# A hybrid transformer layer on one core: the eight superblocks of the banded attention, written out instead of looped

## The chip, the cores and the metric

One NeuronCore of a Trainium2 chip runs the whole kernel as one program. The metric is the device time of one execution in microseconds (us); of several runs the median is taken.

## The reference

The input is `x` of 2 x 2048 tokens with 128 features. Four layers add to it, each on a layer-normalised copy:

```python
x = x + attn_a(layernorm(x))   # banded attention, 16 heads of 64
x = x + ffn(layernorm(x))      # 8 experts, top 2, 128 -> 512 -> 128
x = x + attn_b(layernorm(x))   # full masked attention, one head of 128
x = x + ffn(layernorm(x))
```

In the banded attention queries and keys are rotated (RoPE), tokens are cut into blocks of 128, and a query block sees its own block of keys and the one before it, within a band of 128 positions; then softmax, values, and an output projection with a bias. In the feed-forward layer a router picks two of eight experts for each token.

## The kernel before, in words

The kernel is written engine by engine: each engine has its own instruction stream, and all order between streams comes from semaphores that are incremented and waited for by hand. The stages follow one another: load and first layer norm, banded attention (`window_stage`, L636), a short routing tail, the first expert layer, a layer norm, the full attention, the second expert layer.

The change touches only `window_stage`. The 4096 tokens are 32 tiles of 128, taken as `NSB` = 8 superblocks of four tiles. For each superblock the 16 heads are 8 chunks of two heads. In this text a **turn** is one superblock, `turn(sb, routed)`, and a **chunk** is one of its 8 pairs of heads, c = 0 to 7; each chunk has four steps, b = 0 to 3, one for each tile of queries. Per chunk and step the engines do this:

- TensorE (PE): scores for a step three ahead (L730), four transposes of probabilities for the step ahead (L740), values (L753); at b = 0 and 1 the query and key projection of the chunk two ahead (L700), at b = 2 its value projection (L718), at b = 3 the output projection of the chunk before (L773) and the transposes of the sums (L764).
- VectorE (DVE): mask, scale and running minimum of the scores in one pass (`maxima`, L923), the two swaps of RoPE (L932), the products with the cosine (L936), the bias of the values (L942), the reciprocal of the sums (L949), the normalisation (L955).
- ScalarE (ACT): exponentials with their sums (L842), and the copies out of PSUM (L850, L856, L862, L872).
- GpSimd (POOL): `unit` (L1096) for the chunk two ahead, that is copies of the last keys and values (L1100, L1103), the product with the sine (L1078) and the sum into Q or K (L1085), and between the two rotations `spread` (L1088), which broadcasts the reciprocals into `rb` (L1093) for PE's transposes at L764.
- SyncE (SP) writes zeros to a DRAM table during the first turns and has no part in the turns.

From turn 1 on (`routed`) each turn also routes the superblock before it for the first expert layer, spread over the chunks by hand: statistics at (c, b) = (1, 3), normalisation at (2, 3), logits at (3, 3), `order` at (4, 0), `choose` at (4, 3) on DVE (L473 to L484: four index searches, copies, a cast L479 and three products L480, L482, L484), `accumulate` at (5, 0), the count at (5, 2), `slots` at (5, 3). POOL scatters the rows by eight indirect DMAs (L534): two at c = 5, two at c = 6, four at c = 7. Two more things prepare the next superblock: ACT copies its high halves at (4, 2) (`high_x`, L866), and POOL subtracts them for the low halves at c = 5 (`low_x`, L1057). The last turn has no next superblock, so it has neither, and no projections in its last two chunks.

In every engine's stream turn 0 and turn 7 are written out with Python integers, and turns 1 to 6 are one loop body, run by that engine with its own counter (L832, L908, L1030, L1140). Where the superblock number is a register, each semaphore value and each address that depends on it is worked out by the engine's sequencer (rows of an engine with a q behind its name); with an integer it is a constant. The routing helpers know the difference: behind a wait on a register's value (`hold`, L377) and behind some links of a chain (`link`, L394) they put one more semaphore instruction that stands alone; with integers that is left out. `maxima` and others have their stand-alone instruction (L89) in both forms.

Of the kernel before, what the change touches and what calls it, by code (L numbers as in the profile page):

```python
# [18 lines left out]
NSB = TILES // SB_TILES  # L19
# [616 lines left out]
def window_stage(nc, sems, s, rt):  # L636
# [8 lines left out]
    with ExitStack() as ctx:  # L645
# [24 lines left out]
        def units(sb, c):  # L670

            u = CHUNKS * sb + c
            return u, u + 2, (c + 2) % CHUNKS, (sb if c + 2 < CHUNKS else sb + 1)
# [7 lines left out]
        def past_end(G):  # L681

            return isinstance(G, int) and G > LAST
# [4 lines left out]
        def whole(x):  # L688
            return x.rearrange("p a b c -> p (a b c)")
# [6 lines left out]
        def _(pe):  # L696
# [25 lines left out]
            def scores(c, b, u, G, first=False):  # L722
                if b == 0:
                    pe.wait_ge(S["q_rdy"], START + u + 1)
                    pe.wait_ge(S["k_rdy"], START + u + 1 + CHUNKS)
                for h in range(2):
                    if not first:
                        pe.wait_ge(S["max"], START + 2 * G - 1 + h)
                    r = slice(h * HD, (h + 1) * HD)
                    ins = nc.tensor.matmul(ps[:, h, 0:2 * P], Q[r, c % QBUF, b * P:(b + 1) * P],  # L730
                                           K[r, c, b * P:(b + 2) * P], start=True, stop=True)
                ins.then_inc(S["s"], 1)
# [60 lines left out]
            def turn(sb, routed):  # L793
                for c in range(CHUNKS):
                    u, v, vc, vsb = units(sb, c)
                    for b in range(SB_TILES):
                        G = SB_TILES * u + b
                        if routed and (c, b) in (LOGITS, COUNT):
                            for h in range(2):
                                pe.wait_ge(S["max"], START + 2 * G + 5 + h)  # L800
                            if (c, b) == LOGITS:
                                rt.logits(pe, sb - 1, few)
                            else:
                                rt.count(pe, sb - 1, few)
                        if b == 0:
                            scores(c, 3, u, G + 3)
                        elif not past_end(G + 3):
                            scores((c + 1) % CHUNKS, b - 1, u + 1, G + 3)
                        if routed and (c, b) == TURN:
                            pe.wait_ge(S["pt"], START + G + 1)  # L810
                            rt.turn(pe, sb - 1, whole(pt[:, b % 2, :, :, :]))
                        if routed and (c, b - 1) == TURN:
                            pe.wait_ge(rt.S["xs"], START + sb)
                        if not past_end(G + 1):
                            transposes((b + 1) % SB_TILES, G + 1)
                        if b == 0 and not ends(sb, c):
                            if vc == 0:
                                pe.wait_ge(S["xl"], START + vsb + 1)
                            project_q(v, vc, vsb)
                        if b == 1 and not ends(sb, c):  # L820
                            project_k(v, vc, vsb)
                        if b == 2 and not ends(sb, c):
                            if vc == 0:
                                pe.wait_ge(S["xs"], START + vsb + 1)
                            project_v(v, vc)
                        if b == 3:
                            project_out(u - 1, (c - 1) % CHUNKS, sb)
                            turn_sums(u, ends(sb, c))
                        values(c, b, u, G)

            turn(0, False)
            with pe.Fori(0, NSB - 2) as i:  # L832
                turn(i + 1, True)
            turn(NSB - 1, True)
            project_out(CHUNKS * NSB - 1, CHUNKS - 1, NSB - 1)

        @block.scalar
        def _(act):
            def probabilities(c, b, G):
                act.wait_ge(S["max"], START + 2 * G + 2)  # L840
                for h in range(2):
                    nc.scalar.activation(sc[:, b, h, :], sc[:, b, h, :], ACT.Exp, scale=-1.0,  # L842
                                         bias=mx[:, b, h:h + 1],
                                         accum_out=ls[:, c % 2, b, h:h + 1]).then_inc(S["p"], 1)

            def read_pt(b, G, first=False):
                act.wait_ge(S["t"], START + G + 1)
                if not first:
                    act.wait_ge(S["pv"], START + G - 1)
                nc.scalar.copy(pT[:, b % 2, :, :, :], pt[:, b % 2, :, :, :]).then_inc(S["pt"], 1)  # L850

            def read_q(v, c, v0=False):
                act.wait_ge(S["q_ps"], START + v + 1)
                if not v0:
                    act.wait_ge(S["q_rdy"], START + v)
                nc.scalar.activation(lin[:, 0, :], pj[:, :], ACT.Identity, bias=s.bq[:, c:c + 1]).then_inc(S["q_sb"], 1)  # L856

            def read_k(v, c, v0=False):
                act.wait_ge(S["k_ps"], START + v + 1)
                if not v0:  # L860
                    act.wait_ge(S["k_rdy"], START + v + CHUNKS)
                nc.scalar.activation(lin[:, 1, :], pj[:, :], ACT.Identity, bias=s.bk[:, c:c + 1]).then_inc(S["k_sb"], 1)  # L862

            def high_x(sb):

                nc.scalar.copy(xh[:, bass.ds(sb % 2, 1), :].rearrange("p o t -> p (o t)"),  # L866
                               s.xT[:, bass.ts(sb % NSB, SB)]).then_inc(S["xh"], 1)

            def read_sums(u):
                act.wait_ge(S["r"], START + u + 1 + CHUNKS)  # L870
                act.wait_ge(S["norm"], START + u + 1)
                nc.scalar.copy(rT[:, :], pj[:, :]).then_inc(S["r_sb"], 1)  # L872

            act.wait_ge(s.s_small, 16 * s.n_small)
            high_x(0)
            for v in range(2):
                read_q(v, v, v0=(v == 0))
                read_k(v, v, v0=(v == 0))
            probabilities(0, 0, 0)
            probabilities(0, 1, 1)  # L880
            read_pt(0, 0, first=True)
            def turn(sb, routed):
                for c in range(CHUNKS):
                    u, v, vc, vsb = units(sb, c)
                    for b in range(SB_TILES):
                        G = SB_TILES * u + b
                        if not past_end(G + 2):
                            probabilities((c + (b + 2) // SB_TILES) % CHUNKS, (b + 2) % SB_TILES, G + 2)
                        if routed and (c, b) == TURN:
                            rt.read(act, sb - 1, whole(pt[:, b % 2, :, :, :]))  # L890
                        if not past_end(G + 1):
                            read_pt((b + 1) % SB_TILES, G + 1)
                        if routed and (c, b) == ROOT:
                            rt.root(act, sb - 1)
                        if routed and (c, b) == EXPS:
                            rt.exponentials(act, sb - 1)
                        if b == 0 and not ends(sb, c):
                            read_q(v, vc)
                        if b == 1 and not ends(sb, c):
                            read_k(v, vc)  # L900
                        if b == 2 and c == 4 and not ends(sb, CHUNKS - 1):
                            act.wait_ge(S["k_ps"], START + CHUNKS * sb)
                            high_x(sb + 1)
                        if b == 3:
                            read_sums(u)

            turn(0, False)
            with act.Fori(0, NSB - 2) as i:  # L908
                turn(i + 1, True)
            turn(NSB - 1, True)  # L910

        @block.vector
        def _(dve):
# [112 lines left out]
                        if routed and (c, b) == (5, 3):  # L1026
                            rt.slots(dve, sb - 1)

            turn(0, False)
            with dve.Fori(0, NSB - 2) as i:  # L1030
                turn(i + 1, True)
            turn(NSB - 1, True)
            normalise(CHUNKS * NSB - 1, CHUNKS - 1)
            add_out(NSB)

# [13 lines left out]
        def _(pool):  # L1049
# [86 lines left out]
                    if ends(sb, c):  # L1136
                        spread(u, c)

            turn(0, False)
            with pool.Fori(0, NSB - 2) as i:  # L1140
                turn(i + 1, True)
            turn(NSB - 1, True)

# [694 lines left out]
```

## Time and profile before

| what | us |
|---|---|
| runs (3): lowest, median, highest | 1483.68, 1484.19, 1490.03 |
| profiled execution, first to last instruction (its span) | 1479.5 |
| median of the runs less that span | 4.7 |
| banded attention, PE's output projections of turn 0 (59.09) to the end of the last turn (about 784.7) | 725.6 |
| one looped turn (turns 2 to 5) | 93.4 to 93.5 |
| turn 0 (written out, without routing) | 86.9 |

The profile gives no other time for the profiled execution than its span; the difference to the median is what lies around it. How to read the rows below: stretches are in us from the span's start; a busy engine is one with an instruction of its own in it, so that the length of a stretch less PE's busy time is time in which PE stood. A chunk's stretch runs from the start of its own L773 to that of the next one; "turn" and "chunk" are counted by it. Granted clock 1.00 is TensorE at 2.4 GHz, 0.50 at 1.2 GHz.

### The profile page before, as it was taken

The page shows a single profiled execution, that of the slowest core. Times are in us where ns is not written, and L with a number is a line of the kernel's source. Part 1 is how long each engine was busy: PE and PEld are TensorE (multiplying, and loading weights), DVE is VectorE, ACT ScalarE, POOL GpSimd, SP SyncE. Part 2 cuts the span into 40 slices and gives each one's busy share as a digit, 9 for nine tenths or more (in the row PEclk, how much of TensorE's full clock was granted, in tenths as well). Part 3 has the DMA queues.
Part 4 walks back from the last instruction along what each step waited for, and adds up shares of the span by engine and source line. Part 5 has one row for each costly group of instructions (what it writes and reads, how often), then busy time and mean ns, then how long its engine had stood idle before and what let it go on. Part 6 is the DMA issues. An engine that isn't in the chain of part 4 may idle for free. (4 is left out here: it accounts for less than half of the span.)

```text
span 1479.5 us, 34018 instructions
## 1 busy us (share of the span) xinstructions
PE 1257.6 (85%) x9640; PEld 989.7 (67%) x9640; DVE 1055.1 (71%) x3646; ACT 901.5 (61%) x2287; POOL 770.8 (52%) x798
## 2 busy tenths in 40 slices
PE   3999999999999999999993899908988886359992
PEld 2677766777666776667672899904765665359992
DVE  7566787877878788787875576666886878636664
ACT  2677777777777777777873555405764665235550
POOL 3666667686676866867663366600022222526562
PEclk9899999999999999999996899958999989579996
DMA  8999991000000000000003222130000000122226
GB/s 258 208 213 204 209 202 31 1 16 0 4 12 1 16 1 4 12 1 11 5 10 134 68 75 72 48 114 1 1 16 15 15 15 15 37 55 74 71 68 171
DMA packets 129396, 91.94 MB, mean 62 GB/s; under 512 B 9115, under 2 KB 122030, under 8 KB 128992
## 3 DMA queue, kind: packets, MB, share of 16 engines
q1 hardware_dynamic: 118080, 71.84, 22.1%
q0 software_dynamic: 9248, 16.94, 3.4%
q10 hardware_dynamic: 1920, 1.60, 0.3%
q8 instruction: 42, 0.69, 0.2%
q14 instruction: 106, 0.87, 0.2%
HBM read 30.86 MB, written 61.64 MB: 63 GB/s over the span
## 5 line engine op out<-in xcount | busy, mean ns | idle before, releaser
L923 DVE CUSTOM_DVE_ANT_0 sc<-ps,mask 128x256 f32<-128x256 f32 x512 | 196.6, 421 | 154.4 <-PE ps L730 135.3
L842 ACT ACTIVATE sc<-sc,mx 128x256 f32<-128x256 f32 x512 | 255.0, 501 | 37.1 <-DVE mx L923 36.4
L1078 POOL TENSOR_TENSOR rot<-rot,sin 128x512 f32<-128x512 f32 x128 | 177.5, 1387 | 176.0 <-DVE rot L932 176.0
L1245 POOL DMA_INDIRECT yt<-yo,xt x160 | 166.6, 1041 | 143.0 <-DVE yo L1346 112.9
L534 POOL DMA_INDIRECT xg<-r_xw,r_slot x128 | 127.3, 995 | 171.2 <-DVE r_slot L511 131.2
L850 ACT COPY pT<-pt 128x512 f32<-128x512 f32 x256 | 149.5, 584 | 93.1 <-PE pt L740 84.6
L730 PE MATMUL ps<-K,Q 64*128 64x256 f32 x1024 | 190.7, 432 | 13.6 <-DVE mx L923 13.6
L1305 ACT ACTIVATE hT<-ph,b 128x256 f32<-128x256 f32 x320 | 125.4, 476 | 91.4 <-PE ph L1268 91.3
L740 PE MATMUL pt<-ident,sc 128*128 128x128 f32 x1024 | 168.5, 287 | 1.1 <-ACT sc L842 0.8
L753 PE MATMUL po<-pT,V 128*64 128x128 f32 x2048 | 168.8, 286 | 0.0
L740 PEld LDWEIGHTS pt<-ident,sc 128*128 128x128 f32 x1024 | 108.0, 141 | 84.3 <-issue 54.9
L1286 PE MATMUL py<-w2s,hT 128*128 128x128 f32 x1280 | 156.3, 275 | 1.0 <-ACT hT L1305 1.0
L1286 PEld LDWEIGHTS py<-w2s,hT 128*128 128x128 f32 x1280 | 150.0, 192 | 1.8 <-ACT hT L1305 1.8
L753 PEld LDWEIGHTS po<-pT,V 128*64 128x64 f32 x2048 | 106.9, 136 | 65.1 <-issue 33.6
L1268 PE MATMUL ph<-xh,w1s 128*128 128x256 f32 x640 | 137.7, 298 | 0.0
L730 PEld LDWEIGHTS ps<-K,Q 64*128 64x128 f32 x1024 | 86.0, 186 | 58.3 <-issue 36.3
L936 DVE TENSOR_TENSOR lin<-lin,cos 128x512 f32<-128x512 f32 x128 | 108.6, 849 | 0.0
L1268 PEld LDWEIGHTS ph<-xh,w1s 128*128 128x128 f32 x640 | 107.6, 195 | 0.0
L842 ACT ACTIVATION_READ_ACCUMULATOR sc<-sc,mx 128x1 f32 x512 | 97.5, 190 | 0.0
L1501 PEld LDWEIGHTS bpo<-bV,bpT 128*128 128x128 f32 x544 | 79.5, 210 | 24.9 <-issue 20.8
L932 DVE STREAM_SHUFFLE rot<-lin 128x512 f32<-128x512 f32 x128 | 94.1, 735 | 0.2
L1268 PE MATMUL ph<-xl,w1s 128*128 128x256 f32 x320 | 91.8, 287 | 0.0
(235 smaller groups left out, 2630.4 us busy)
## 6 DMA issues: line engine op xcount, KB each, us to landing
xg<-zeros SPq DMA_DIRECT2D x76, 520.0 KB, 9.6
xt<-xg SPq DMA_DIRECT2D x80, 130.0 KB, 2.1
got<-yt SPq DMA_DIRECT2D x32, 256.0 KB, 4.6
yt<-yo,xt POOLq DMA_INDIRECT x160, 2.3
xg<-r_xw,r_slot POOLq DMA_INDIRECT x128, 2.3
w<-in_w SPq DMA_DIRECT2D x1, 2048.0 KB, 8.2
out_x<-x SPq DMA_DIRECT2D x8, 256.0 KB, 4.4
x<-in_hidden SPq DMA_DIRECT2D x6, 256.0 KB, 8.3
```

The lines of the kernel that those rows point to most:

```text
L534: self.nc.gpsimd.indirect_dma_start(out=rows, out_offset=bass.IndirectOffsetOnAxis(ap=self.slot[:, self.buf(g), r, t:t + 1], axis=0), in_= ...
L730: ins = nc.tensor.matmul(ps[:, h, 0:2 * P], Q[r, c % QBUF, b * P:(b + 1) * P], K[r, c, b * P:(b + 2) * P], start=True, stop=True)
L740: ins = nc.tensor.transpose(pt[:, b % 2, h, kb, :], sc[:, b, h, kb * P:(kb + 1) * P], s.ident[:, :])
L753: ins = nc.tensor.matmul(po[h * HD:(h + 1) * HD, c % 2, b * P:(b + 1) * P], V[:, c, b + kb, h, :], pT[:, b % 2, h, kb, :], start=(kb == 0) ...
L842: nc.scalar.activation(sc[:, b, h, :], sc[:, b, h, :], ACT.Exp, scale=-1.0, bias=mx[:, b, h:h + 1], accum_out=ls[:, c % 2, b, h:h + 1]).th ...
L850: nc.scalar.copy(pT[:, b % 2, :, :, :], pt[:, b % 2, :, :, :]).then_inc(S["pt"], 1)
L923: nc.vector.tensor_tensor_reduce(sc[:, b, h, :], ps[:, h, 0:2 * P], (mask0 if b == 0 else mask)[:, :], -float(HD) ** -0.5, 3e38, ALU.add, ...
L1078: nc.gpsimd.tensor_tensor(rot[:, which, :], rot[:, which, :], s.sin[:, pos(sb)], ALU.mult).then_inc(S["pool"], 1)
L1245: nc.gpsimd.indirect_dma_start(out=s.yt, out_offset=bass.IndirectOffsetOnAxis(ap=xt[:, k, r, HID:HID + 1].bitcast(U32), axis=0), in_=yo[:, ...
L1268: ins = nc.tensor.matmul(ph[:, k % 2, i, :], w[a], x[:, k % 2, :], start=(n == 0), stop=(n == 2))
L1286: ins = nc.tensor.matmul(py[:, k % 2, r * P:(r + 1) * P], hT[:, k % 2, i, r * P:(r + 1) * P], w2s[:, k % 2, i, :], start=(i == 0), stop=(i ...
L1305: nc.scalar.activation(hT[:, k % 2, i, :], ph[:, k % 2, i, :], ACT.Gelu_apprx_tanh, bias=s.b1[:, bass.ds(e * HCHUNKS + i, 1)]).then_inc(S[ ...
```

## The change

All four compute engines call the same `turn` eight times from Python; the loop instruction is gone, and every `sb` is an integer. Nothing else is edited; the order of the work on each engine stays.

```diff
@@ tensor
-            turn(0, False)
-            with pe.Fori(0, NSB - 2) as i:
-                turn(i + 1, True)
-            turn(NSB - 1, True)
+            for sb in range(NSB):
+                turn(sb, sb > 0)
             project_out(CHUNKS * NSB - 1, CHUNKS - 1, NSB - 1)
@@ scalar, vector, gpsimd: the same edit
-            turn(0, False)
-            with act.Fori(0, NSB - 2) as i:
-                turn(i + 1, True)
-            turn(NSB - 1, True)
+            for sb in range(NSB):
+                turn(sb, sb > 0)
```

## Rows read from the trace of the kernel before

**Rows 1.** The page, busy time of each engine over the span

```profile
PE 1257.6 (85%) x9640; PEld 989.7 (67%) x9640; DVE 1055.1 (71%) x3646; ACT 901.5 (61%) x2287; POOL 770.8 (52%) x798
```

**Rows 2.** Windows, turns 0, 4: length; PE, PEld, DVE, ACT, POOL busy; clock; DMA

```profile
59.09:145.96 86.87, 86.87 (x722) 61.84 (x721) 56.38 (x203) 66.44 (x185) 57.41 (x60) 1.00 1.14 209
...
426.06:519.56 93.50, 90.76 (x738) 64.93 (x737) 73.12 (x253) 69.28 (x190) 66.05 (x69) 1.00 0.02 7
```

**Rows 3.** Windows, looped turn 4, behind the output projections of chunks 1, 3, 4

```profile
436.97:448.81 11.84, 11.27 (x93) 8.02 (x91) 10.69 (x37) 9.23 (x22) 8.05 (x9) 1.00 0.00 1
...
461.09:471.95 10.86, 10.86 (x92) 7.73 (x91) 8.18 (x34) 8.81 (x25) 5.55 (x8) 1.00 0.00 0
471.95:485.49 13.54, 12.12 (x97) 8.81 (x95) 11.94 (x47) 8.46 (x23) 8.55 (x10) 1.00 0.00 1
```

**Rows 4.** Windows, chunks 7 and 0: across the loop's edge, out of it

```profile
601.15:623.88 22.73, 22.20 (x183) 15.53 (x182) 15.20 (x52) 16.04 (x46) 17.62 (x19) 1.00 0.04 14
...
696.01:718.42 22.41, 21.94 (x182) 15.49 (x181) 14.55 (x52) 16.48 (x46) 17.45 (x19) 1.00 0.04 13
```

**Rows 5.** Windows, written-out turn 7, behind the projections of chunks 1, 4

```profile
718.42:730.05 11.63, 11.17 (x92) 8.00 (x91) 10.68 (x37) 9.23 (x22) 8.08 (x9) 1.00 0.01 2
...
753.20:764.94 11.74, 11.74 (x96) 8.57 (x95) 10.50 (x46) 8.46 (x23) 6.90 (x9) 1.00 0.01 2
```

**Rows 6.** Lines L728 (PE), L908 (ACT's loop edge): ns, first, last start

```profile
L728 PEldq ALU_OP  x128: 32/32/36, 240.5 to 610.5; - x128
...
L908 ACTq COMPARE_BRANCH  x4: 45/45/45, 322.6 to 602.7; - x4
L908 ACTq FUSED_REGOPS  x4: 78/78/78, 325.0 to 605.2; - x4
```

**Rows 7.** Timeline of ACT, then PE, across the edge after turn 4

```profile
512.06 0.51 ACT L842 ACTIVATE sc<-sc,mx 128x256 f32<-128x256 f32 x1 [2.32 <-DVE mx L923]
...
513.21 0.65 PE L740 MATMUL pt<-ident,sc 128*128 128x128 f32 x4 [0.35 <-ACT sc L842]
514.26 0.49 PE L700 MATMUL pj<-xh,wkh 128*128 x1 [0.40 <-ACT lin L856]
```

**Rows 8.** Timeline of PE in chunk 0 of turn 7

```profile
708.40 0.66 PE L764 MATMUL pj<-ident,rb 128*128 128x128 f32 x4 [0.47 <-POOL rb L1093]
```

**Rows 9.** Timeline of DVE, POOL, PE, chunk 4 of turn 4 (from 471.95)

```profile
474.09 1.30 DVE L479 CAST r_tf<-r_ti 128x32 f32<-128x32 uint32 x1
475.43 1.21 DVE L480 TENSOR_TENSOR r_hot<-iota,r_tf 128x32 f32<-128x32 f32 x1
...
477.47 0.42 DVE L923 CUSTOM_DVE_ANT_0 sc<-ps,mask 128x256 f32<-128x256 f32 x1 [0.38 <-DVE r_both L484]
...
474.08 1.27 POOL L1085 TENSOR_TENSOR K<-lin,rot 128x512 f32<-128x512 f32 x1 [0.20 <-POOL rot L1078]
475.30 1.28 POOL L1057 TENSOR_TENSOR xl<-xT,xh  x1
...
477.96 1.04 PE L730 MATMUL ps<-K,Q 64*128 64x256 f32 x4 [1.42 <-DVE mx L923]
```

**Rows 10.** Timeline of DVE, POOL, chunk 4 of turn 7 (from 753.20)

```profile
754.92 1.30 DVE L479 CAST r_tf<-r_ti 128x32 f32<-128x32 uint32 x1
756.26 0.19 DVE L480 TENSOR_TENSOR r_hot<-iota,r_tf 128x32 f32<-128x32 f32 x1
...
757.13 0.42 DVE L923 CUSTOM_DVE_ANT_0 sc<-ps,mask 128x256 f32<-128x256 f32 x1 [0.22 <-DVE r_both L484]
...
754.91 1.27 POOL L1085 TENSOR_TENSOR K<-lin,rot 128x512 f32<-128x512 f32 x1 [0.20 <-POOL rot L1078]
```

**Rows 11.** DMA queues, 60:145 (q8), 240:600 (q14): packets, MB, share

```profile
q8 instruction: 6, 0.10, 0.5%
...
q14 instruction: 38, 0.31, 0.3%
```

**Rows 12.** Windows, behind chunk 4 of turn 6; clock third from the end

```profile
658.85:673.88 15.03, 13.61 (x96) 9.84 (x95) 11.94 (x47) 8.46 (x23) 8.59 (x10) 0.89 0.00 1
```

More of the change, by code:

```diff
@@ L1027, in turn @@
                             rt.slots(dve, sb - 1)
[L1029 to L1032, printed above, removed]
+            for sb in range(NSB):
+                turn(sb, sb > 0)
             normalise(CHUNKS * NSB - 1, CHUNKS - 1)
@@ L1137, in turn @@
                         spread(u, c)
[L1139 to L1142, printed above, removed]
+            for sb in range(NSB):
+                turn(sb, sb > 0)
 def expert_stage(nc, sems, tag, s, result=None):
```

## The prediction, made before the changed kernel was built

> **What bounds the kernel now.** I read the page first: PE is the busiest engine, 85% of the span [rows 1]. Only the banded attention is touched, so I cut it into turns, then into stretches from one chunk's output projection to the next, and asked where PE stands. In turn 0, written out and without routing, it never stands: 86.87 us of 86.87, eight chunks of 10.86 us [rows 2]. That is the floor. A looped turn takes 93.50 us, with PE busy for 90.76 [rows 2]. So it stands for 2.7 us; the other 3.9 us over turn 0 are work that routing gives to PE, and waits too short to leave a hole between its pipelined matmuls. Whatever the edit does to DVE, ACT or POOL counts only through these.
>
> The useful accident is that turn 7 is already written out with constants: it is the changed code, routing included, in the same execution. So I compare stretch by stretch, looped turns against turn 7, and ask in each what made PE wait.
>
> **What the change removes, part by part.**
>
> *Registers on PE: nothing.* One line of PE alone works out 128 wait values of 32 ns in four turns [rows 6], and there are several such lines. But PE's sequencer runs ahead of its matmuls: the stretch behind chunk 3 takes 10.86 us in a looped turn, with registers, just the floor of turn 0 with constants [rows 2, 3]. The cover is PE's own queue of matmuls; where it runs dry, another engine is late.
>
> *The loop's edge.* The branch itself takes ACT 45 ns, but the next instruction of its stream comes 2.4 us later (322.6, then 325.0) [rows 6]. Over one edge ACT stands for 2.32 us ahead of its exponentials [rows 7]; the releaser in that row is only the last semaphore it asked for. DVE has the same edge. PE notices less: 0.35 us for probabilities, 0.40 for the queries' PSUM [rows 7]. Chunks 7 and 0 together take 22.73 us across the edge; where turn 6 falls out of the loop into turn 7, no branch is taken, and they take 22.41 [rows 4]. That is still 0.7 above 2 x 10.86, since in chunk 0 PE waits 0.47 us for POOL's broadcast [rows 8], which comes late because POOL has just issued four scatter DMAs; in the loop PE's own delay hides this. So a wait for ACT gives way to one for POOL, and an edge is worth 0.32 us, not 1.0. There are five edges taken: 1.6 us. Bounds: 0 (POOL comes later still) to 1.0 us each (POOL in time). I take turn 7's own value.
>
> The Trainium skill (Advanced Engine Details and Errata, Control Flow Timing) prices a compare-and-branch at about 108 ns; by it alone the five edges would be worth 0.5 us. The trace has a shorter branch and a far longer silence behind it, which fits another page of the Trainium skill (Runtime: NRT & Kernel Launch, Instruction fetch mechanics): a taken branch to code outside the small instruction buffer waits for a fetch. The sum goes by the rows.
>
> *Statistics behind chunk 1.* 11.84 us looped, 11.63 in turn 7 [rows 3, 5]: the chain on DVE loses some register gaps. That is 0.21 us in each of six turns, 1.3 us. Bounds: 0 to 0.57 each, PE's whole hole there (11.84 - 11.27).
>
> *`choose` behind chunk 4.* This is the dearest stretch: 13.54 us, PE standing 1.42 us for DVE's minima [rows 3, 9]. Turn 7 has 11.74 and no hole [rows 5], but it lacks `high_x` and `low_x`, which turns 1 to 6 keep, so its time can't simply be copied. I rebuild it. DVE's cast starts as POOL begins its sum into K, and lasts 1.30 us instead of a fraction, until POOL is done; then the first product lasts 1.21 us, until `low_x` is done [rows 9]. In turn 7 the product takes 0.19 us, as no `low_x` is there [rows 10]. After the change the cast still meets the sum into K, as it did in turn 7 for 1.30 us [rows 10], and `low_x` still follows, so both blocks stay. What moves is their start: POOL's sum into K comes 2.13 us behind the output projection looped (474.08 - 471.95) and 1.71 us in turn 7 (754.91 - 753.20) [rows 9, 10], as DVE's swaps and products ahead of it are free of register work. That gives 0.42 us. The gap ahead of the next minima shrinks from 0.38 to 0.22 us [rows 9, 10]: another 0.16. The hole of 1.42 us becomes 0.84. Beside the hole PE is busy 0.38 us longer than in turn 7 (12.12 against 11.74) [rows 3, 5], as score matmuls are spread out while each waits for a minimum; of that I take 0.10, as DVE stays late. So 0.68 us in each of six turns: 4.1 us. Bounds: 0 (nothing moves; no wait grows, so no loss) to 1.80 (the whole difference to turn 7).
>
> *The other stretches.* Behind chunks 2, 3, 5 and 6 I count nothing: PE bounds them, or waits of routing that stay. A few hundredths of POOL's scatter may come back behind chunk 6, as PE arrives earlier.
>
> *What it adds.* Code. In the loop PE fetches none: between 240 and 600 us only the other engines' queue of instructions moves, 38 packets; PE's own 16 KB packets, six in a written-out turn, are absent [rows 11]. Written out, PE streams some 30 packets more in turns 2 to 6. I cost them at nothing: in turn 0 six of them arrived under a DMA load far heavier than any later one, and PE did not stand at all [rows 2, 11]. Eight scatter DMAs a turn are unchanged, no wait is added, SP has nothing in the turns.
>
> **The sum.** 1.6 + 1.3 + 4.1 = 7.0 us less than the profiled execution's span of 1479.5. The median of the runs is 1484.19, 4.7 us above that span, and nothing around it changes: 1484.2 - 7.0 = **1477.2 us**, a gain of 0.47%.
>
> One thing is left out of the sum. In turn 6 the same stretch took 15.03 us, at a mean granted clock of 0.89 [rows 12]: for a part of it PE had the lower of its two levels, and it cost 1.5 us. Turn 4 had the same hole and kept a clock of 1.00 [rows 3]. With the hole cut by 0.6 us the drop may not come, or come elsewhere: 0 to 1.5 us more gain.
>
> **Rivals.**
>
> *Only the edges and chunk 1.* DVE's early start in chunk 4 is eaten by its meeting with POOL, or returned behind chunk 6, where PE waits for the broadcast that follows the scatters. Then 2.9 us: 1481.3. For it: both blocks of DVE are as long as POOL's instructions, whatever DVE's own pace [rows 9]; against: POOL's start hangs on DVE's swaps, and was 0.42 us earlier in turn 7 [rows 10].
>
> *The hole behind chunk 4 closes,* as in turn 7: 6 x 1.80 + 2.9 = 13.7 us, 1470.5. It needs the product at L480 to slip in ahead of `low_x`, or both to miss POOL. Against: `low_x` follows the sum into K with no gap (474.08 + 1.27 and 475.30) [rows 9]. By the Trainium skill (SBUF — State Buffer, on the shared port pair) the pair of ports that DVE and POOL share is an exclusive lock and the loser "fully blocks"; the 1.30 and 1.21 us agree with that, and it speaks against this rival.
>
> *Slower: PE starves for code.* The loop's body stays in PE's buffer; written out, about 6 packets a turn, 30 in all, must come in time. A packet takes about 1.1 us of a DMA engine (an estimate: 0.5% of 16 engines' 85 us, over six packets) [rows 11]. If PE stood for half of each, 17 us: 1484.2 + 17 - 7 = 1494.2. It decides from 0.23 us a packet (7.0 / 30). Against: turn 0 and turn 7 stream so and show no such hole. By the Trainium skill (Runtime: NRT & Kernel Launch, Instruction fetch mechanics) crossing such a block is mostly hidden, which those turns bear out.
>
> **The numbers.** The forecast has 0.62, only the edges 0.20, the closed hole 0.11, starving 0.07. The range must hold the first two: its low end is the forecast with the clock's 1.5 us and the rest of the spread (6 x 0.28 = 1.7), 1474.0; its high end is the edges alone with half of chunk 1's gain lost, 1482.0. A measurement of this kernel can tell about 0.5%, 7.4 us, from no change; that bound is 1476.8, just below the forecast. Of its 0.62 I put 0.28 beyond it, for the clock; with the closed hole, faster by over 0.5% is 0.39, within 0.5% 0.54, slower 0.07.
>
> **What would show it.** Right: looped ACT and DVE silences of over 2 us gone at every start of a turn; in their place PE waiting 0.4 to 0.5 us for `rb` at L764 in chunk 0; behind chunk 4 a hole of about 0.8 us in PE, with cast and product still over 1.2 us each; turns of some 92.2 us. Wrong: a hole of 1.2 us and more there (first rival), none (second), holes of PE beside q8 packets (third), or turns that don't differ from 93.4.

## The result, and the profile after

The changed kernel takes **1469.31 us** (median of 4 runs, 1467.79 to 1470.73), the kernel before, run beside it, 1484.86 (4 runs, 1483.68 to 1490.03). The ratio is 0.9885, with a 95% interval of 0.9854 to 0.9915: 15.5 us or 1.15% less, more than twice the 7.0 us of the sum, and outside the predicted range. In the changed kernel's profiled execution the span is 1466.0 us.

The page, busy time of each engine over the span (answers to [rows 1]):

```profile
PE 1249.2 (85%) x9640; PEld 985.0 (67%) x9640; DVE 1051.4 (72%) x3646; ACT 904.2 (62%) x2287; POOL 769.2 (52%) x798
```

The busy instructions are there in the same numbers (the whole program has 31758 in place of 34018, the difference on the sequencers), and no engine is busy for more than 9 us less. What went is time between instructions. Windows of the changed kernel, with the columns of [rows 2]: chunks 7 and 0 at the first start of a turn that was a loop edge, then the stretch behind chunk 1, the stretch behind chunk 4 of turn 2, and turns 1 to 6:

```profile
224.48:246.90 22.42, 21.95 (x183) 15.50 (x182) 14.48 (x52) 16.48 (x46) 17.17 (x19) 1.00 0.99 173
246.90:258.53 11.63, 11.17 (x92) 8.00 (x91) 10.68 (x37) 9.23 (x22) 8.07 (x9) 1.00 0.72 121
281.68:294.45 12.77, 11.83 (x97) 8.62 (x96) 11.52 (x46) 8.46 (x23) 8.10 (x10) 1.00 0.01 3
143.94:695.35 551.41, 540.89 (x4419) 388.33 (x4417) 435.65 (x1513) 419.19 (x1140) 393.55 (x408) 1.00 0.24 42
```

Where a loop edge was, 22.73 [rows 4] has become 22.42, and 22.41 to 22.55 at all five places. Behind chunk 1, 11.84 [rows 3] has become 11.63 to 11.67 in the six turns. Behind chunk 4, 13.54 [rows 3] is now 12.77 in turns 1 and 2 and 12.59 to 12.62 in the other four. The other stretches are the same to about 0.2 us, but for chunk 5 of turn 5 (11.77 for 11.08). Timeline of DVE, POOL and PE behind chunk 4 of turn 2 and, last, of PE in chunk 0 of the same turn (code lines are some 4 to 6 lower than before: L919 is the minima, L1079 the sum into K, L1051 `low_x`, L1087 the broadcast into `rb`):

```profile
283.39 1.30 DVE L479 CAST r_tf<-r_ti 128x32 f32<-128x32 uint32 x1
284.73 1.22 DVE L480 TENSOR_TENSOR r_hot<-iota,r_tf 128x32 f32<-128x32 f32 x1
...
286.63 0.42 DVE L919 CUSTOM_DVE_ANT_0 sc<-ps,mask 128x256 f32<-128x256 f32 x1 [0.22 <-DVE r_both L484]
...
283.39 1.27 POOL L1079 TENSOR_TENSOR K<-lin,rot 128x512 f32<-128x512 f32 x1 [0.20 <-POOL rot L1072]
284.62 1.28 POOL L1051 TENSOR_TENSOR xl<-xT,xh 128x512 fp32r<-128x512 f32 x1
...
287.21 0.73 PE L730 MATMUL ps<-K,Q 64*128 64x256 f32 x2 [0.94 <-DVE mx L919]
...
236.87 0.66 PE L764 MATMUL pj<-ident,rb 128*128 128x128 f32 x4 [0.47 <-POOL rb L1087]
```

Cast and product are still 1.30 and 1.22 us, each as long as the POOL instruction beside it [rows 9]. Both begin 1.71 us behind the output projection (283.39 - 281.68), which is turn 7's value [rows 10], the gap ahead of the next minima is 0.22, and PE's hole of 1.42 us [rows 9] is 0.94, or 0.76 to 0.80 in the later turns. In chunk 0 PE now waits for POOL's broadcast, for which it did not wait in a looped turn. PE's waits by releaser from 145 to 697 us, that is in turns 1 to 6 and the start of turn 7 (total us, times, longest), have only these two kinds left:

```profile
PE ps L730 <- DVE mx L919: 8.0, 13, 0.9
PE pj L764 <- POOL rb L1087: 3.0, 6, 0.6
```

The queues of instructions between 240 and 600 us (packets, MB, share of the DMA engines; answers to [rows 11]) show the code that PE now streams, 24 packets:

```profile
q8 instruction: 24, 0.39, 0.5%
...
q14 instruction: 22, 0.18, 0.2%
```

So each change that the prediction expected in the turns is there. From the first output projection to the last the two profiled executions differ by 9.6 us (724.3 and 714.7): 1.6 at the edges, 1.2 behind chunk 1, 6.6 behind chunk 4, of which 1.5 is the clock drop of turn 6 [rows 12], which has no counterpart after. That is 8.0 us without the drop, against 7.0 in the sum. The spans differ by 13.5: the first output projection comes 2.0 us earlier, and behind the last there are 1.8 us less. The code there is the same; TensorE had its lower level at other moments of the first 60 us (3.4 and 10.2 us of it before, 10.2 after). The start of the first output projection goes from 56.5 to 61.5 us over the runs below, whatever the kernel.

Eight us were explained, 15.5 were measured. One number of the prediction's base was wrong on its face. Every run that has both shows a device time 1.8 us above its span: 1467.79 beside 1466.0 here, 1477.89 beside 1476.1 in the first experiment. So the profiled execution of before (1479.5) was one of about 1481.3 us, below every run that was shown, and the other 2.9 us of the 4.7 were inside those runs and not around the span.

### The profile page after: what moved, and what is told of

Read it like the earlier page. It is cut to its first block and busy times, and to the rows that moved or that the text cites. A ratio compares the mean times of both kernels' runs of the same rounds, so it can differ in the third digit from the quotient of the medians.

```text
span 1466.0 us, 31758 instructions
## 1 busy us (share of the span) xinstructions
PE 1249.2 (85%) x9640; PEld 985.0 (67%) x9640; DVE 1051.4 (72%) x3646; ACT 904.2 (62%) x2287; POOL 769.2 (52%) x798
## 5 line engine op out<-in xcount | busy, mean ns | idle before, releaser
L919 DVE CUSTOM_DVE_ANT_0 sc<-ps,mask 128x256 f32<-128x256 f32 x512 | 197.1, 421 | 155.9 <-PE ps L730 146.7
L932 DVE TENSOR_TENSOR lin<-lin,cos 128x512 f32<-128x512 f32 x128 | 104.1, 813 | 0.0
L1079 POOL TENSOR_TENSOR Q<-lin,rot 128x512 f32<-128x512 f32 x64 | 85.1, 1330 | 13.9 <-POOL rot L1072 13.0
```

The source lines that it names most:

```text
L919: nc.vector.tensor_tensor_reduce(sc[:, b, h, :], ps[:, h, 0:2 * P], (mask0 if b == 0 else mask)[:, :], -float(HD) ** -0.5, 3e38, ALU.add, ...
```

## The experiments

**The two accounts.** The theory: the parts are worth what the sum says, some 7 to 8 us, and what is beyond that lies in the executions of before, where something in the looped turns costs more in most of them than in the one that was profiled. The rival: one of the parts is worth about twice what the profile lets it seem, so that the whole difference is there at any time and on any chip.

### The two kernels again

Both kernels unchanged, twelve runs each, in a comparison of their own.

> The kernel before, unchanged, five rounds. Between the two profiled executions the attention's turns account for 9.6 us (8.0 of waits, 1.5 of a clock drop), but the medians differ by 15.5. Theory A (the profiled execution of before was a favourable one; its clock varies from run to run): the runs' spans spread by several us with the mean granted clock, the device time stands a constant 1.8 us above each span, and the median span is about 1482, 2 to 3 above the profiled 1479.5. Theory B (the change saves time outside the span): spans near 1479.5, device times 4.7 or more above them.

Measured: 1478.64 us (1475.44 to 1480.89); ratio to before in the same comparison 0.9991 (0.9966 to 1.0016).

> The changed kernel again, beside e1 on one chip. Theory A: 12 to 16 us below e1 by the medians, of which 8 us are waits in the turns and the rest goes with a higher mean clock; drops of the clock inside turns 1 to 6 rarer than in e1. Theory B: the same device time, but the spans differ by about 8 to 10 only.

Measured: 1469.87 us (1465.08 to 1471.11), ratio 0.992 (0.9891 to 0.9949). On this chip the two are 8.8 us apart: the changed kernel takes the same time as in the first comparison, and it is the kernel before that is 6 us quicker. That speaks against the rival. Of the theory's own numbers the constant 1.8 us above the span came; the two sizes did not: the median span was to be about 1482 and is about 1476.9 (1478.64 less 1.8), and the two kernels were to be 12 to 16 us apart. The 35 other runs of the kernel before in this comparison have a median of 1479.97 but reach 1494.2, so long executions occur on this chip too. The profiled execution of the repeated kernel before shows the edge and the hole as before, here at the first of its five edges and behind chunk 4 of turn 2:

```profile
228.05:250.79 22.74, 22.07 (x182) 15.51 (x181) 14.94 (x52) 16.04 (x46) 17.66 (x19) 1.00 0.04 14
285.78:299.31 13.53, 12.12 (x97) 8.81 (x96) 11.93 (x47) 8.46 (x23) 8.56 (x10) 1.00 0.00 1
```

In none of its six turns did the clock drop. SP's writes of zeros end at 224.5 us in it, just before the first edge. In the profile of before they end at 229.2; in the changed kernel's first profile, at 258.8. Which chip those two profiles come from is not known, and it need not be the same one.

### DVE alone written out

```diff
 # vector
-            turn(0, False)
-            with dve.Fori(0, NSB - 2) as i:
-                turn(i + 1, True)
-            turn(NSB - 1, True)
+            for sb in range(NSB):
+                turn(sb, sb > 0)
```

> Only VectorE's stream is written out; PE, ACT and POOL loop. If DVE's register work makes the holes: behind chunk 4 the hole falls from 1.42 to 0.76 to 0.95 us, behind chunk 1 from 0.57 to 0.46, together 5 to 6 us in six turns; the edges keep ACT's silence and PE's holes of 0.35 and 0.40, so 0 to 0.5 us there. Rival: POOL's own register work sets the start of its sum into K, and the hole behind chunk 4 only falls by the 0.16 us between the last product and the minima, to about 1.26.

Measured: 1470.63 us (1468.85 to 1474.73), ratio 0.9936 (0.9909 to 0.9962). Windows of the edge, the stretch behind chunk 1 and the one behind chunk 4 of turn 2:

```profile
225.11:247.73 22.62, 22.04 (x183) 15.49 (x181) 14.73 (x52) 16.06 (x46) 17.34 (x19) 1.00 0.04 13
...
247.73:259.37 11.64, 11.27 (x93) 8.02 (x91) 10.70 (x37) 9.24 (x22) 8.07 (x9) 1.00 0.00 1
...
282.51:295.10 12.59, 11.92 (x96) 8.63 (x95) 11.34 (x46) 8.46 (x23) 8.15 (x10) 1.00 0.00 1
```

Over the six turns the stretch behind chunk 1 takes 11.64 to 11.67 us and the one behind chunk 4 12.42 to 12.59 us; the two profiles of the changed kernel have 11.63 to 11.67 and 12.41 to 12.79. PE's hole behind chunk 4 is 0.49 to 0.67 us, even below the 0.76 to 0.95 expected, although PE, ACT and POOL still loop and still work out their waits. So the gain in these two stretches is DVE's own, as the sum had it. The edges keep most of their price (22.56 to 22.77 us).

### Everything but DVE written out

The edit of the change on PE, ACT and POOL, with DVE's loop kept.

> The counterpart of e4: PE, ACT and POOL written out, only DVE loops. If the work of DVE's registers makes the two holes: behind chunk 4 1.2 to 1.42 us and behind chunk 1 0.57, as before, and DVE's own silence of 2.6 us stays at each edge; then within 2 us of e1. Rival (holes go with any engine's registers, POOL's in the first place): the hole behind chunk 4 falls below 1.0 us and half of the gain is kept.

Measured: 1483.63 us (1478.67 to 1488.13), ratio 0.9991 (0.9971 to 1.0012). Three engines without their loops gain nothing that these ten runs can tell: the kernel before in the same comparison has 1484.26 us (13 runs). The time was expected within 2 us of the repeated kernel before (1478.64) and came 5 us above it. The holes stay: 1.33 to 1.49 us behind chunk 4, and 11.83 to 11.85 us for the stretch behind chunk 1, in all six turns. So DVE's loop alone is enough to make them. The profile shows more than that: this execution has both of the costs that the first profile did not show at this size. Line L1026, DVE's edge (ns, first and last start), at the first and last of the two edges in the window, then the timeline of DVE and PE across the first:

```profile
L1026 DVEq COMPARE_BRANCH  x2: 72/72/72, 227.6 to 327.7; - x2
L1026 DVEq FUSED_REGOPS  x2: 85/89/93, 235.3 to 330.5; - x2
...
235.65 0.42 DVE L919 CUSTOM_DVE_ANT_0 sc<-ps,mask 128x256 f32<-128x256 f32 x1 [7.49 <-issue]
...
236.23 1.19 PE L730 MATMUL ps<-K,Q 64*128 64x256 f32 x3 [4.13 <-DVE mx L919]
...
242.09 0.01 DVE L928 LOAD_MASK_SELECT rot<-lin  x1 [3.33 <-issue]
```

The same line in the repeated kernel before, where no zeros were being written:

```profile
L1030 DVEq COMPARE_BRANCH  x2: 72/72/72, 228.2 to 321.6; - x2
L1030 DVEq FUSED_REGOPS  x2: 85/89/93, 231.0 to 324.4; - x2
```

At 327.7 the next instruction of DVE's stream is there 2.8 us behind the branch, as in the repeated kernel before. At 227.6, while SP's zeros are written (until 256.8 here), it takes 7.7 us, a second silence of 3.33 us follows, and PE stands for 4.13 us. The windows of chunk 7 with the edge, chunk 0, and the stretch behind chunk 4 of turn 1:

```profile
227.51:245.36 17.85, 13.72 (x93) 9.59 (x91) 6.07 (x25) 8.46 (x23) 9.37 (x11) 0.81 1.23 173
245.36:257.17 11.81, 11.07 (x92) 7.75 (x91) 8.86 (x29) 8.24 (x23) 8.28 (x9) 1.00 0.88 146
...
190.54:205.39 14.85, 13.52 (x96) 9.82 (x95) 11.76 (x47) 8.46 (x23) 8.65 (x10) 0.89 1.10 178
```

The edge took 29.66 us (17.85 + 11.81) in place of 22.73, and the granted clock was 0.81 over the first of these windows, in which PE's hole lies. And behind chunk 4 the clock fell in three of six turns, for 1.5 to 1.6 us each, where the first profile had one. What follows is that an edge is not one price: it depends on what the DMA queues do at that moment. A copy on each side that moves only the zeros can test it.

The Trainium skill (Runtime: NRT & Kernel Launch, Instruction fetch mechanics) says that a taken branch to code outside the small buffer must fetch it by DMA before execution goes on. The two silences agree with it, 2.8 us with idle queues and 7.7 us with full ones. So do the packets of the instruction queue q14, 8 KB each: in the repeated kernel before the first two start 1.0 and 2.4 us behind DVE's branch (229.20 and 230.59, behind 228.18), under the zeros 3.1 and 5.1 us behind it (230.72 and 232.76, behind 227.64). For which engine each packet is, the trace does not say.

### The zeros moved away from the edge

On both kernels SP holds the zeros of the second table back until turn 6.

```diff
 # SP's loop over the tables
+                if done is s.s_zeroed2:
+                    sp.wait_ge(S["res"], START + 7)
```

> The kernel before; SP writes the second DRAM table's zeros only from turn 6 on (the output is the same). In e8 the zeros were still being written at the first loop edge (until 257 us), and DVE's next instruction came 7.6 us after its branch instead of 2.6. Theory: at an edge the fetch of code waits behind the zeros' packets, on chips where these last past 230 us, and this is why the looped kernel's runs reach from 1475 to 1494 and the prediction's base was too low. Then here: all five edges 11.7 to 11.9 us, no run above 1483, a median 2 to 8 us below the kernel before of the same call. Rival (the spread is TensorE's clock alone): median and spread as the kernel before.

Measured: 1482.79 us (1476.73 to 1486.45), ratio 0.9969 (0.9949 to 0.999), 3.0 us less than the median of before (1485.75), 4.6 by the ratio. All five edges are now quiet; the first and the last:

```profile
230.40:253.12 22.72, 22.12 (x182) 15.52 (x181) 15.05 (x52) 16.05 (x46) 17.63 (x19) 1.00 0.04 14
...
606.36:629.10 22.74, 22.10 (x182) 15.52 (x181) 15.00 (x52) 16.05 (x46) 17.65 (x19) 1.00 0.29 62
```

But the twelve runs reach over 10 us, and the profiled one is among the longest (1486.45). Its windows behind chunk 4, turns 1 to 6, show why:

```profile
192.36:208.68 16.32, 14.89 (x96) 10.78 (x95) 12.54 (x47) 8.46 (x23) 9.49 (x10) 0.79 0.01 2
288.11:303.13 15.02, 13.60 (x97) 9.82 (x95) 11.93 (x47) 8.46 (x23) 8.58 (x10) 0.89 0.00 1
383.00:396.36 13.36, 12.12 (x97) 8.81 (x96) 11.76 (x47) 8.47 (x23) 8.61 (x10) 1.00 0.00 1
476.21:491.04 14.83, 13.59 (x97) 9.81 (x95) 11.73 (x47) 8.46 (x23) 8.64 (x10) 0.88 0.00 1
570.86:584.21 13.35, 12.12 (x96) 8.80 (x95) 11.75 (x47) 8.46 (x23) 8.60 (x10) 1.00 0.00 1
664.08:678.92 14.84, 13.61 (x96) 9.83 (x95) 11.75 (x47) 8.46 (x23) 8.63 (x10) 0.89 1.22 186
```

Four of six turns met the lower clock, which makes 7.6 us in this one execution (2.97 + 1.67 + 1.48 + 1.49, each against 13.35): the same hole, followed by the drop or not. The expectation (no run above 1483) had no place for that, and so missed the longer runs. The mean granted clock of the twelve runs goes the same way: the three shortest (1476.73 to 1476.90) have 0.932 to 0.934, the three longest (1485.81 to 1486.45) 0.924 to 0.925. A second thing besides the zeros, then, makes executions of the looped kernel differ.

> The changed kernel with the same put-off. It has no branch to wait at, and PE streams its code in turn 0 under the zeros without standing; so both theories expect the time of e2 within 1.5 us, and a difference to e9 of 7 to 9 us, the sum's 7.0 and a little of the clock.

Measured: 1470.74 us (1469.73 to 1472.53), ratio 0.9895 (0.9869 to 0.992). The changed kernel, without the branches, gains nothing (it had 1469.31 and 1469.87 us). But the pair is 12.1 us apart (1482.79 less 1470.74), where 7 to 9 were expected: with no edge under zeros in either kernel, some 4 us remain beyond the 8.0 of the turns, and the lower clock behind chunk 4 is what the windows above show for them.

### More zeros, across three edges

On both kernels SP writes zeros into two further DRAM tables that nobody reads, so that its writes go on to about 495 us in the kernel before.

```diff
-            for xg, done in zip(s.xg, (s.s_zeroed, s.s_zeroed2)):
+            for xg, done in zip((*s.xg, *s.spare), (s.s_zeroed, s.s_zeroed2, s.s_x[0], s.s_x[0])):
```

> The kernel before; SP writes zeros to two spare DRAM tables as well, so that the writing lasts past the third loop edge (to about 420 us or later). Theory: now each of the first three edges can wait for code: chunks 7 and 0 there 24 to 31 us in place of 22.7, the time 5 to 25 us above the kernel before. Rival (clock): no longer edges, time within 2 us of the kernel before.

Measured: 1492.97 us (1485.86 to 1499.28), ratio 1.0046 (1.0022 to 1.007). The five edges in order, three under the zeros and two behind them:

```profile
225.55:253.65 28.10, 25.22 (x182) 17.74 (x181) 14.63 (x52) 16.24 (x46) 17.02 (x19) 0.88 1.10 172
325.61:351.86 26.25, 23.86 (x183) 16.81 (x181) 14.92 (x52) 16.46 (x46) 17.50 (x19) 0.93 1.05 172
424.87:452.10 27.23, 24.53 (x183) 17.04 (x181) 14.90 (x52) 16.34 (x46) 17.49 (x19) 0.94 1.04 170
522.59:545.42 22.83, 22.08 (x183) 15.52 (x181) 14.96 (x52) 16.04 (x46) 17.75 (x19) 1.00 0.04 14
616.08:638.92 22.84, 22.07 (x183) 15.52 (x181) 14.94 (x52) 16.03 (x46) 17.76 (x19) 1.00 0.04 14
```

The three cost 3.5 to 5.4 us more than a quiet edge, a granted clock of 0.88 to 0.94 with them. ACT's branch and the next instruction of its stream, first and last of the three edges under the zeros:

```profile
L908 ACTq COMPARE_BRANCH  x3: 45/45/54, 227.1 to 426.5; - x3
L908 ACTq FUSED_REGOPS  x3: 78/78/83, 232.1 to 430.9; - x3
```

ACT's silences at the three are 5.0, 3.5 and 4.4 us (2.4 to 2.7 at quiet edges), DVE's 3.4, 5.6 and 4.6 us (2.8). This is the whole looped kernel, so it is the price that an edge has in the kernel before when zeros are written across it.

> The changed kernel with the same spare zeros. Theory: code that runs straight on is fetched ahead, so the zeros cost nothing: time of e2 within 2 us, PE with the holes of e2 alone. Rival (written out, PE starves for code under traffic, the prediction's slower case): holes of PE beside its instruction packets in turns 1 to 4, time 5 us or more above e2.

Measured: 1469.47 us (1467.6 to 1474.13), ratio 0.9886 (0.9858 to 0.9913), no longer than the changed kernel by itself. The first start of a turn, and turns 1 to 6:

```profile
227.92:250.33 22.41, 21.94 (x183) 15.49 (x182) 14.49 (x52) 16.49 (x46) 17.17 (x19) 1.00 1.17 175
...
147.32:698.98 551.66, 541.05 (x4419) 388.44 (x4417) 436.18 (x1513) 419.46 (x1140) 393.87 (x408) 1.00 0.68 115
```

With a DMA share of 0.68 over the six turns in place of 0.24, they take 551.66 us in place of 551.41. PE streams its written-out code through this traffic and waits for none of it: the third rival falls where it had its best chance.

### A loop that doesn't loop

Meant to part the registers from the edges: six loops of one pass each, on every engine.

```diff
-            with eng.Fori(0, NSB - 2) as i:
-                turn(i + 1, True)
+            for k in range(1, NSB - 1):
+                with eng.Fori(k, k + 1) as i:
+                    turn(i, True)
```

> Six loops of one pass each: no branch backwards, but registers and the extra stand-alone instructions stay. If the sum's terms are right: the edges' gain alone. Chunks 7 and 0 take 22.4 us together, PE waits about 0.47 us for POOL's broadcast; behind chunk 4 the hole stays at 1.42 us, behind chunk 1 at 0.57. So 1.6 us below e1 in the turns, plus or minus the clock. Rival (the registers cost nothing and the whole gain hangs on the branch): as fast as e2.

Measured: 1469.35 us (1467.76 to 1471.45), ratio 0.9919 (0.9894 to 0.9944). The experiment failed: between 240 and 500 us DVE's sequencer has 2 ALU instructions in place of the looped kernel's 274, so the counter of a loop of one pass had become a constant, and registers and edges went together. It shows only that a branch that is not taken back costs nothing that can be seen.

### What is left behind chunk 4 and in chunk 0

Two moves on the changed kernel test what the sum says of the time that remains. First, `low_x` leaves the place right behind the sum into K; POOL does it later in the same unit, behind the copies, and waits for DVE's part of the routing first.

```diff
 # in unit(), behind the copies of the last keys and values
+                if low is not None:
+                    if routed:
+                        pool.wait_ge(rt.S["both"], START + low)
+                    low_x(low + 1)
```

> The changed kernel, but POOL's low_x of the next superblock stands inside the unit of chunk 5, behind its two copies, and in routed turns waits for DVE's accumulate. If what is left of the hole behind chunk 4 (0.76 to 0.94 us) is the product at L480 waiting for low_x, as the prediction had it: that product falls from 1.2 to 0.2 us, the hole closes, the stretch goes from 12.4 to 12.8 down to about 11.75, and six turns save 4 to 6 us against e2. Rival (DVE is late there by its own work, POOL or not): the stretch keeps 12.4 us or more and the time is that of e2.

Measured: 1465.34 us (1460.87 to 1466.72), ratio 0.9855 (0.9816 to 0.9893). The window behind chunk 4 of turn 2 and its timeline of DVE and POOL:

```profile
284.92:296.50 11.58, 11.58 (x96) 8.41 (x95) 10.33 (x46) 8.35 (x23) 8.26 (x10) 1.00 0.01 3
```

```profile
286.66 0.18 DVE L479 CAST r_tf<-r_ti 128x32 f32<-128x32 uint32 x1
286.87 1.15 DVE L480 TENSOR_TENSOR r_hot<-iota,r_tf 128x32 f32<-128x32 f32 x1
...
286.65 1.32 POOL L1079 TENSOR_TENSOR K<-lin,rot 128x512 f32<-128x512 f32 x1 [0.20 <-POOL rot L1072]
291.01 1.28 POOL L1051 TENSOR_TENSOR xl<-xT,xh 128x512 fp32r<-128x512 f32 x1 [2.35 <-DVEq L489]
```

PE does not stand at all, and the stretch takes 11.58 us, 1.0 to 1.2 less than in the changed kernel. In detail it came otherwise than expected: here the cast slipped in, the product waited out the sum into K, and then nothing stood behind it. Taking one of the two blocks away is enough to make the hole go. The Trainium skill (SBUF — State Buffer, Who interferes with whom) says that a DVE instruction with two SBUF inputs contends with a GpSimd instruction that reads SBUF. The trace agrees: the product, which has two, ended with POOL's sum (288.02 and 287.97).

Second, the last two of the four scatters at c = 7 move to chunk 0 of the next turn.

```diff
-                        rt.scatter(pool, sb - 1, (2, 3))
+                        rt.scatter(pool, sb - 1, (2, 3) if sb == NSB - 1 else (2,))
+                    if routed and c == 0 and sb > 1:
+                        rt.scatter(pool, sb - 2, (3,))
```

> The changed kernel, but the two scatter DMAs of the fourth tile move from chunk 7 to chunk 0 of the next turn (in the last turn they stay). If PE's wait of 0.47 us for rb in chunk 0 comes from four DMAs in a row on POOL: the wait goes, chunk 0 takes 10.9 us in place of 11.55 in turns 2 to 7, and the time falls by 3.5 to 4 us against e2, unless chunk 1 takes up a wait for rb (then by 2 or less). Rival (rb is late for another reason, such as the queue behind turn 6's edge): chunk 0 keeps 11.55 and nothing is gained.

Measured: 1465.93 us (1465.25 to 1467.07), ratio 0.9871 (0.9836 to 0.9907). Chunks 7 and 0 at the first start of a looped turn:

```profile
223.76:245.48 21.72, 21.72 (x182) 15.47 (x181) 14.52 (x52) 16.49 (x46) 17.70 (x19) 1.00 1.02 180
```

That is 2 x 10.86, the floor, and the five later starts of a turn take 21.72 us too: POOL's four scatters in a row were what held the broadcast back. The 0.7 us that the prediction left to them at each start of a turn are there.

With both moves in one kernel:

> The moves of e5 and e6 together. If the two waits are apart, the gains add: 7.5 to 10 us below e2, near 1461. If one hides the other, no more than the larger of the two.

Measured: 1459.27 us (1457.21 to 1460.18), ratio 0.9826 (0.9791 to 0.9861), the quickest of all, 10.6 us below the repeated changed kernel, where 7.5 to 10 were expected. PE's waits over turns 1 to 6 have one kind left, the 0.5 us behind chunk 1:

```profile
PE ps L730 <- DVE mx L919: 2.9, 6, 0.5
```

## Why the prediction was wrong

**What held.** The prediction's account of the turns was right in mechanism, part by part, as the profile after shows, with DVE alone behind both stretches, as the runs with only DVE written out and only DVE looped show. Chunk 1 was worth 1.2 us where the sum had 1.3. `choose` behind chunk 4 was worth 5.1 us (6.6 less the 1.5 of the clock) where the sum had 4.1: the hole came out at 0.76 to 0.94 us against 0.84, and PE's spread-out matmuls gave back more than the 0.10 that was taken. The five quiet edges were worth 1.6 us, the sum's figure, and the wait for POOL's broadcast stands in their place. Code streaming cost nothing, and still nothing at nearly three times the DMA share.

**What failed: the edge term's upper bound.** "Bounds: 0 to 1.0 us each" came from edges that were all quiet. In the execution that was profiled the zeros ended at 229.2 us, when the first branches were just being taken (DVE's at 227.7, ACT's at 229.2), and its trace showed no other case. Where the zeros go on, one edge costs 3.5 to 5.4 us more in the looped kernel, and 6.9 more where DVE alone loops. The prediction said of SP that it "has nothing in the turns", held the DMA load of turn 0 to be "far heavier than any later one", and took no price for a branch that meets the zeros. The window of turn 1 before shows that the load went on to the first edge, at a mean share of 0.92 beside turn 0's 1.14 [rows 2]:

```profile
145.96:239.27 93.31, 90.70 (x738) 64.86 (x737) 73.08 (x253) 69.28 (x190) 65.58 (x69) 1.00 0.92 179
```

By the comparison with the zeros put off, 1.5 to 7.6 us of the kernel before's time (1 less the ends of its interval, times 1485.75) are this one meeting.

**What failed: the clock term.** "0 to 1.5 us more gain" was one drop in one execution, left out of the sum. In the five profiled executions with the hole of 1.07 to 1.49 us behind chunk 4 (both of before, and those with DVE looped, the zeros put off and more zeros) 10 of 30 holes were followed by a stretch at the lower clock, which cost 1.5 to 1.7 us eight times and 2.9 to 3.0 twice. That is 3.6 us for an execution on average (18 / 5), from 0 to 7.6; two of the five were among the longest of their runs, so the average may be high. In the seven executions in which DVE does not loop back and the hole is 0.49 to 0.98 us, the lower clock followed none of 42.

**What failed: the base.** "Nothing around it changes" was applied to 4.7 us of which only 1.8 lie around the span. The other 2.9 were the cue that the profiled execution was a quick one, and that the usual one holds something that it does not show.

The sum from the runs: 8 us in the turns, 3.5 to 5.4 for the first edge, some 3.6 for the clock, 15.1 to 17.0 together, against 15.5 measured. In the repeated comparison, where the zeros ended before the first edge and no drop was seen in the one profile, 8.8 were measured. On the chip of the zeros' experiments the medians give 15.0 (1485.75 less 1470.74): 3.0 for the edge, by the zeros put off, and, if the turns are worth the same 8.0 there, 4.0 left for the clock. How the 15.5 of the first comparison divide between the edge and the clock is not settled: the runs of before in the first comparison have no trace but the profiled one, and where the zeros ended in each of them isn't known. The pace of the zeros also differs (for the same work they end at 220 to 225 us in four profiles on one chip and at 257 to 258 in four on another), and why was not found. Nor was it settled which part of DVE's earliness is register work and which the stand-alone instructions, since the experiment for it failed.

**The rivals.** Of "only the edges and chunk 1" and "the hole closes" neither came: the hole is between them, where the forecast put it. The measured 1469.31 lies close to the 1470.5 of the closed hole, but by luck: that gain came from the edge and the clock, and the hole did not close. It closed when `low_x` was moved, and the stretch then took 11.58 us, near the 11.74 of turn 7 [rows 5]. "PE starves for code" fell.

## What to carry to other kernels

Check how the one profiled execution stands to the other runs before taking its durations as typical: if its device time is below all of them, look for what in the code meets by chance (here a branch and a burst of DMA writes, and a hole behind which the clock fell in some executions only), and price the bad meeting from a row where it happens or bound it widely. A loop on the engines is cheap where the DMA queues are quiet at its edge and dear where they are full (here 22.7 us for the two chunks, and 26.3 to 28.1). Where a chain on DVE ends just too late for PE, look at what POOL runs beside it; moving one POOL instruction took away a hole that writing out the loop had only halved.

## What the runs showed of the hardware that was not expected

- The silence behind a taken branch, 2.8 us on DVE with quiet queues, was 3.4 to 7.7 us at the four edges under DMA writes of some 170 GB/s, with a second one of 2.5 to 4.5 us a few instructions later at three of the four.
- Straight code did not suffer from the same traffic: six turns took 551.66 us at a DMA share of 0.68 and 551.41 at 0.24.
- Behind one and the same stretch, PE's holes of 1.07 to 1.49 us were followed by the lower clock in 10 cases of 30, with both outcomes in one execution; the drop cost as much as the hole (1.5 us) or twice that.
